# Two cross-attentions, two feed-forward layers: probabilities of the second attention turned by DMA and mixed in bfloat16 parts

### What does this kernel compute?

```python
def _L1_xattn_ref(input_Q, input_K, input_V, Wq, bq, Wk, bk, Wv, bv, Wo):
    Q = _proj(input_Q, Wq, bq)
    K = _proj(input_K, Wk, bk)
    V = _proj(input_V, Wv, bv)
    scores = jnp.einsum('bhqd,bhkd->bhqk', Q, K) / np.sqrt(DK).astype(np.float32)
    attn = jax.nn.softmax(scores, axis=-1)
    context = jnp.einsum('bhqk,bhkd->bhqd', attn, V)
    context = context.transpose(0, 2, 1, 3).reshape(input_Q.shape[0], -1, H * DK)
    return jnp.einsum('bse,de->bsd', context, Wo)
...
x = x + _L0_xattn_ref(ctx_1024, ctx_1024, _layernorm(x, axis=-1), mask_Bx1xSxS2_ik1, ...)
x = x + _L0_ffn_ref(_layernorm(x, axis=-1), ...)
x = x + _L1_xattn_ref(_layernorm(x, axis=-1), ctx_1024, ctx_1024, ...)
x = x + _L1_ffn_ref(_layernorm(x, axis=-1), ...)
```

### What was edited?

The probabilities are no longer transposed on TensorE. ScalarE casts each half (eight heads) of a tile's probabilities to bfloat16 in a new tile `parts_p`, padded to 128 columns a head, GpSimd subtracts to make the low part, and a DMA transpose of 2048 columns turns both parts into `probs_t`. The mix takes three bfloat16 products for each fp32 product of before. In `context` the values are split likewise and stored as two bfloat16 parts, with DVE's biased sum in a buffer of its own. The queue that issues the turns also loads the batches and the first expert's weight chunks, so its program is reordered by tile, and the scratch for descriptors made by software is set to 4096 bytes.

```diff
@@ -157,7 +157,8 @@
         keys = [keys0, sb("keys1", [P, 2, CH[1], BK], BF16)]
-        values = [values0, sb("values1", [P, BLOCKS, CH[1] * P])]
+        biased = sb("biased", [P, 2, CH[1] * P])
+        values1 = sb("values1", [P, BLOCKS, 2, CH[1] * P], BF16)
@@ -165,6 +166,7 @@
+        values_high = sem("values_high"); values_low = sem("values_low")
@@ -210,11 +212,12 @@
                 elif n == 1 and kind == "values" and hi == CH[n] * P:
-                    wait_out(sp, u)
-                    target = values1_out.rearrange("b k n -> (b k) n")
-                    sp.dma_start(target[i * P:i * P + rows_of(i), :], values[1][0:rows_of(i), i, :]
-                                 ).then_inc(stored, 16)
-                    made += 1
+                    sp.wait_ge(values_low, 2 * i + 2)
+                    for a in range(2):
+                        target = values1_out[a].rearrange("b k n -> (b k) n")
+                        sp.dma_start(target[i * P:i * P + rows_of(i), :], values1[0:rows_of(i), i, a, :]
+                                     ).then_inc(stored, 16)
+                        made += 1
             sp.wait_ge(stored, 16 * made)
@@ -230,6 +233,14 @@
             pool.wait_ge(ident_made, 2)
+            made = 0
+            for kind, n, i, lo, hi in products:
+                if n == 1 and kind == "values":
+                    r = rows_of(i)
+                    made += 1
+                    pool.wait_ge(values_high, made)
+                    nc.gpsimd.tensor_tensor(values1[0:r, i, 1, lo:hi], biased[0:r, i % 2, lo:hi],
+                                            values1[0:r, i, 0, lo:hi], ALU.subtract).then_inc(values_low, 1)
@@ -267,6 +278,10 @@
                 if n == 1 and kind == "values":
+                    r = rows_of(i)
+                    wait_out(act, u)
+                    nc.scalar.activation(values1[0:r, i, 0, lo:hi], biased[0:r, i % 2, lo:hi], ACT.Copy
+                                         ).then_inc(values_high, 1)
                     continue
@@ -275,7 +290,7 @@
-                    nc.scalar.activation(values[0][:, i, lo:hi], src[0:KEYS, :], ACT.Copy
+                    nc.scalar.activation(values0[:, i, lo:hi], src[0:KEYS, :], ACT.Copy
@@ -307,7 +322,9 @@
                     dve.wait_ge(product_ready, u + 1)
-                    nc.vector.tensor_tensor(values[1][0:r, i, lo:hi], src[0:r, :], bv_row[0:r, lo:hi], ALU.add
+                    if i >= 2:
+                        dve.wait_ge(values_low, 2 * (i - 2) + lo // 512 + 1)
+                    nc.vector.tensor_tensor(biased[0:r, i % 2, lo:hi], src[0:r, :], bv_row[0:r, lo:hi], ALU.add
                                             ).then_inc(product_low, 1)
@@ -585,8 +602,7 @@
-    QUARTERS = 4
-    PER = H // QUARTERS
+    PER = H // 4
@@ -606,6 +622,7 @@
         total = sb("total", [P, 2, 2, HALF])
+        parts_p = sb("parts_p", [P, 2, 2, HALF, P], BF16)
         bq = sb("bq", [P, CH])
@@ -645,13 +662,14 @@
         query = [wide[i][:, half_way:2 * half_way].rearrange("p (a c n) -> p a c n", a=2, c=CH) for i in range(2)]
-        probs_t = deep[0].bitcast(F32).rearrange("p (t h n) -> p t h n", t=2, h=H)
+        probs_t = deep[0].rearrange("p (t m a h n) -> p t m a h n", t=2, m=2, a=2, h=HALF)
         mixed_t = deep[1][:, 0:MC * D].rearrange("p (t a c n) -> p t a c n", t=2, a=2, c=CH)
         stage = [plan.weights13[:, 0, i, KD - 1, :].bitcast(F32) for i in range(2)]
-        values = plan.raw[0:KEYS, :, :]
+        values = plan.raw[0:KEYS, :, :].rearrange("p b n -> p (b n)").bitcast(BF16).rearrange(
+            "p (b a n) -> p b a n", b=2, a=2)
         above_end = e[0:1, 0, :, :].rearrange("p h n -> p (h n)")[:, 0:SLOTS * (E - 1)].rearrange(
@@ -675,7 +693,9 @@
         exp_done = sem("exp_done"); summed = sem("summed"); inverted = sem("inverted")
-        probs_ready = sem("probs_ready")
+        probs_made = sem("probs_made"); probs_high = sem("probs_high"); probs_low = sem("probs_low")
+        parts_zeroed = sem("parts_zeroed")
+        probs_turned = [sem(f"probs_turned{m}") for m in range(2)]
         unit_ready = sem("unit_ready"); unit_copied = sem("unit_copied"); unit_low = sem("unit_low")
@@ -744,8 +764,6 @@
-            for q in range(QUARTERS if 1 <= step <= NT else 0):
-                place(("flip", step - 1, q), by_dve=False)
@@ -782,7 +800,7 @@
             sp.dma_start(raw_o, w["wo_t"].rearrange("(k p) n -> p k n", p=P)).then_inc(wo_in, 16)
-            for b in range(B):
+            def batch_in(b):
                 if b >= 2:
@@ -790,15 +808,41 @@
                     sp.wait_ge(unit_ready, unit["mix", TPS * (b - 1) - 1, 1] + 1)
-                sp.dma_start(values[:, b % 2, :], w["values"][b]).then_inc(values_in[b % 2], 16)
-            sp.wait_ge(unit_ready, unit["query", B - 1, CH - 1] + 1)
-            sp.wait_ge(scores_ready, 2 * TPS * (B - 1))
-            for n in range(PER13):
+                for a in range(2):
+                    sp.dma_start(values[:, b % 2, a, :], w["values"][a, b]).then_inc(values_in[b % 2], 16)
+
+            def probs_turn(t, m):
+                sp.wait_ge(probs_low, 2 * t + m + 1)
+                if t >= 2:
+                    sp.wait_ge(unit_ready, unit["mix", t - 2, m] + 1)
+                sp.dma_start_transpose(out=probs_t[:, t % 2, m, :, :, :].rearrange("p a h n -> p (a h) n"),
+                                       in_=parts_p[:, m, :, :, :].rearrange("p a h n -> p (a h n)")
+                                       ).then_inc(probs_turned[m], 16)
+
+            def chunk_load(n):
+                if n == 0:
+                    sp.wait_ge(unit_ready, unit["query", B - 1, CH - 1] + 1)
+                    sp.wait_ge(scores_ready, 2 * TPS * (B - 1))
                 if n == EARLY:
                 sp.dma_start(raw_chunk(n), weight_rows(w["w13"], w["w2"], 0, n)).then_inc(chunk_in[n % 2], 16)
+
+            batch_in(0)
+            batch_in(1)
+            for t in range(NT):
+                for m in range(2):
+                    probs_turn(t, m)
+                if t % TPS == 1 and 2 <= t // TPS + 1 < B:
+                    batch_in(t // TPS + 1)
+                if t == SPLIT_AT - 1:
+                    chunk_load(0)
+                    chunk_load(1)
+                if t >= SPLIT_AT:
+                    chunk_load(t - SPLIT_AT + 2)
+            for n in range(EARLY, PER13):
+                chunk_load(n)
             for i in range(SENT):
@@ -808,6 +852,7 @@
             nc.gpsimd.memset(router[:, :, :], 0.0).then_inc(router_zeroed, 1)
+            nc.gpsimd.memset(parts_p[:, :, :, :, :], 0.0).then_inc(parts_zeroed, 1)
             nc.gpsimd.memset(ones_f[:, :], 1.0).then_inc(ones_made, 1)
@@ -853,12 +898,19 @@
+            def probs_rest(t, half):
+                pool.wait_ge(probs_high, 2 * t + half + 1)
+                nc.gpsimd.tensor_tensor(parts_p[:, half, 1, :, 0:KEYS], heads(e[:, t % 2, half, :]),
+                                        parts_p[:, half, 0, :, 0:KEYS], ALU.subtract).then_inc(probs_low, 1)
+
             for step in range(STEPS):
+                for half in range(2 if 1 <= step <= NT else 0):
+                    probs_rest(step - 1, half)
                 for half in range(2 if step < NT else 0):
                     nc.gpsimd.tensor_tensor(now, now, total[:, step % 2, half, :].unsqueeze(2).broadcast_to(
-                        [P, HALF, KEYS]), ALU.mult).then_inc(probs_ready, 1)
+                        [P, HALF, KEYS]), ALU.mult).then_inc(probs_made, 1)
                 if step >= TAIL - 1:
@@ -956,29 +1008,21 @@
-            def flip(t, q):
-                u = unit["flip", t, q]
-                pe.wait_ge(probs_ready, 2 * t + q // 2 + 1)
-                ring_free(u)
-                for c in range(PER):
-                    last = nc.tensor.transpose(bank(u)[0:KEYS, c * P:(c + 1) * P],
-                                               heads(e[:, t % 2, q // 2, :])[:, q % 2 * PER + c, :], core.ident[:, :])
-                last.then_inc(unit_ready, 1)
-
             def mix(t, m):
                 u = unit["mix", t, m]
-                pe.wait_ge(unit_copied, copied[unit["flip", t, 2 * m + 1]])
+                pe.wait_ge(probs_turned[m], 16 * (t + 1))
                 if t % TPS == 0 and m == 0:
-                    pe.wait_ge(values_in[b % 2], 16 * (b // 2 + 1))
+                    pe.wait_ge(values_in[b % 2], 32 * (b // 2 + 1))
                 ring_free(u)
                 for cc in range(PER):
-                    for g in range(HPC):
-                        at = (PER * m + cc) * P + g * DH
-                        last = nc.tensor.matmul(bank(u)[g * DH:(g + 1) * DH, cc * P:(cc + 1) * P],
-                                                values[:, b % 2, at:at + DH],
-                                                probs_t[0:KEYS, t % 2, (2 * m + g) * PER + cc, :],
-                                                start=True, stop=True)
+                    for a, d in PRODUCTS:
```

(37 more changed lines are left out.)

### What does the profiler show before the change?

How to read it: one execution, slowest core, us unless ns; L and a number is a source line. 1 busy time by engine, 2 the same in 40 slices (tenths; PEclk the granted TensorE clock), 3 DMA queues, 4 the chain that set the end, 5 groups by cost and what they waited for, 6 DMA issues and landing times. The chain is left out here.

```text
span 2777.7 us, 43447 instructions
## 1 busy us (share of the span) xinstructions
PE 2369.4 (85%) x14611; PEld 1235.9 (44%) x14791; DVE 1542.1 (56%) x2416; ACT 1036.8 (37%) x1682; POOL 1093.7 (39%) x936
## 2 busy tenths in 40 slices
PE   8799965566666589999999689999999999999991
PEld 5466642222222255555555334444444444444440
DVE  4688879899998556665666742222223222322226
ACT  2355547778887444544455311111111111111110
POOL 0144422677777411233334672042246510561205
PEclk9799986888899789999999789999999999999995
DMA  6400013334444800011011264344355533554527
GB/s 240 138 2 2 2 62 125 125 125 164 168 166 172 300 6 10 11 40 41 36 41 62 107 165 108 64 123 104 89 138 155 133 93 79 148 147 102 138 63 268
DMA packets 340546, 295.99 MB, mean 107 GB/s; under 512 B 249077, under 2 KB 252149, under 8 KB 339909
## 3 DMA queue, kind: packets, MB, share of 16 engines
q1 hardware_dynamic: 317381, 214.58, 26.6%
q0 software_dynamic: 23040, 79.72, 9.0%
HBM read 101.77 MB, written 136.64 MB: 86 GB/s over the span
## 5 line engine op out<-in xcount | busy, mean ns | idle before, releaser
L2145 PE MATMUL e_gate_up<-weights,keys 128*128 x3337 | 745.3, 380 | 20.3 <-issue 16.6
L2209 DVE TENSOR_TENSOR e_mid<-e_gate,e_gate_up 128x512 f32<-128x512 f32 x142 | 97.7, 688 | 764.2 <-ACT e_gate L2184 764.2
L2145 PEld LDWEIGHTS e_gate_up<-weights,keys 128*128 128x128 bf16 x3408 | 334.0, 98 | 419.9 <-issue 19.4
L2158 PE MATMUL e_out<-weights,e_mid_t 128*128 x1668 | 377.5, 379 | 3.5 <-ACT e_y_rows L2192 0.9
L2184 ACT ACTIVATE e_gate<-e_gate_up 128x512 f32<-128x512 f32 x142 | 84.8, 597 | 640.9 <-PE e_gate_up L2145 640.9
L2158 PEld LDWEIGHTS e_out<-weights,e_mid_t 128*128 128x128 bf16 x1704 | 166.7, 98 | 203.2 <-issue 3.7
L1601 PE MATMUL f_out<-f_w,hidden 128*128 128x512 f16 x512 | 141.2, 402 | 100.0 <-ACT hidden L1720 99.4
L860 POOL TENSOR_TENSOR a_e<-a_e,a_total 128x616 f32<-128x616 f32 x64 | 76.5, 1215 | 377.4 <-DVE a_total L1221 377.3
L1532 POOL TENSOR_TENSOR f_shared<-f_shared 128x512 f32<-128x512 f32 x128 | 180.1, 1408 | 100.3 <-DVE f_shared L1832 100.3
L1521 POOL TENSOR_TENSOR hidden<-hidden,f_up_row 128x512 f32<-128x512 f32 x128 | 179.4, 1412 | 86.6 <-ACT f_up_row L1752 86.6
L2043 POOL TENSOR_TENSOR e_token<-e_token 1x1 f32<-1x1 f32 x6 | 1.1, 183 | 506.2 <-PE e_out L2158 506.2
(11 more groups left out here) (295 smaller groups left out, 3854.4 us busy)
## 6 DMA issues: line engine op xcount, KB each, us to landing
sorted_x<-f_zero_row SPq DMA_DIRECT2D x8, 8448.0 KB, 24.3
raw_weights<-in_w POOLq DMA_DIRECT2D x88, 512.0 KB, 4.3
sorted_y<-f_zero_row SPq DMA_DIRECT2D x1, 18176.0 KB, 72.1
sorted_y<-e_y_rows SPq DMA_DIRECT2D x71, 256.0 KB
x<-in_x SPq DMA_DIRECT2D x4, 2048.0 KB, 20.9
out<-x SPq DMA_DIRECT2D x32, 256.0 KB
hidden<-in_w_t SPq DMA_DIRECT2D x1, 4096.0 KB, 18.0
f_shared<-in_w_t SPq DMA_DIRECT2D x1, 4096.0 KB, 13.6
```

The lines of the kernel that those rows point to most:

```text
L2145: last = nc.tensor.matmul(gate_up[half][:, part, :], x_t[:, u, a, k, :], plan.weights13[:, bass.ds(expert % 2, 1), b, k, col:col + 512], s ...
L2158: last = nc.tensor.matmul(out[:, :], mid_t[:, u, j // (MC // 2), a, j % (MC // 2), :], plan.weights2[:, bass.ds(expert % 2, 1), b, j, :], ...
L2209: nc.vector.tensor_tensor(mid[:, half, :], gate[:, half, :], gate_up[half][:, 1, :], ALU.mult).then_inc(mid_made, 1)
```

### How long did it take before?

| | before |
|---|---|
| median of three runs (lowest to highest) | 2756.41 us (2753.48 to 2756.77) |
| profiled execution: span | 2777.7 us |
| busy in it: PE / DVE / ACT / POOL | 2369.4 / 1542.1 / 1036.8 / 1093.7 us |
| scores of the second attention, first to last product | 990.7 to 1526.3 us |
| transposes of the probabilities, first to last | 1002.8 to 1551.1 us |
| experts, from the first product on | from about 1610 us |

### What happened to the run time?

Change in run time: -0.57%.

The median of five runs is 2741.43 us (2737.01 to 2801.73), against 2756.77 us for the kernel before beside it; the ratio is 0.9943, 95% interval 0.9928 to 0.9958. The kernel is about 15 us faster. The run of 2801.73 us, at a granted clock of 0.88 where the others have 0.92, is left out of the ratio. The profiled execution took 2741.0 us.

A forecast was written before the change was run, and what follows sets the result against it. TensorE was taken to bound the second attention: 19 to 45 us saved over 32 tiles, less 3 to 6 us for the last tiles, about 3 us in context and a few us for waits, gave 2732 us, range 2700 to 2775.

The forecast's parts named there:

- TensorE sets the time of the second attention, so the stage shortens by what a tile costs it: Second attention: TensorE, busy 95.45 us of 100, sets the time; the stage shortens by TensorE's tile cost unless probabilities arrive late.
- 32 fp32 products become 96 bfloat16 ones, 2.6 to 3.4 us for 1.97, a balance of 0.6 to 1.4 us a tile: Mix: 2.01 us of transposes removed, products 1.97 us become 2.6 to 3.4; 19 to 45 us less over 32 tiles.
- The second half's turn lands 10 to 14 us into the step, just in time in short steps: Cast, subtract, DMA turn (5 to 7 us) before the mix: just in time in 13.3 us steps, early with projections.
- the strongest way to a loss: Turns take 8 us a half or wait behind scatters; about 2820 us at worst, 2775 if only short steps; slower 0.23.
- The rival: For the high-part-only run: turns and GpSimd's subtract hold short steps; 30 us less or more, at most 2711; no chance given.
- 3 to 6 us for the last tiles: Last tiles of the second attention: nothing covers the new path's latency, so 3 to 6 us come off the gain.
- a wait behind the scatters: Turns wait behind the scatters; TensorE then stands about 2 us more than it saves in each of 32 steps.
- About 3 us at the end of the context stage: End of the context stage: the split of the values follows the last product, taking about 3 us off the gain.

### Why the forecast of a gain held, and which of its steps did not

The main cause. The change takes 2.45 us of TensorE's time from each of the 32 tiles: the sixteen fp32 transposes, 2.0 us, and 0.44 us of the mix, 1.97 to 1.53. That is 78 us, of which the runs show some 15 (2756.77 to 2741.43 us), because the time counts only in steps where TensorE is the limit, and new waits took part of it back. With the time of the transposes alone put back on TensorE the kernel took 2772.66 us, 31 us more: the two steps of a batch that also hold projections grew by 2.2 us each, the first step by 1.5, and the second step of the five batches with all their work did not grow at all.

What ate the gain. In the second step of five batches a chain of the other engines sets the time. ScalarE's normalized rows for the next queries shared two buffers with the rows for the router, and so waited until GpSimd had split the latter; behind that wait stood, in ScalarE's fixed order, the new casts of the probabilities and the copy of the mix, for which DVE and then TensorE waited 3.64 us (1.25 before, when the same buffers were already shared). The step grew from 14.5 us to between 17.1 and 18.6. With two more buffers, and the waits that go with them, it fell to 12.4 us (in one batch 14.1) and the kernel to 2715.22 us, 26 us under the change as it was made. That is the largest single loss, and this run shows its cause. Part of it is TensorE's clock: in these five steps the granted clock was 1.00 before, 0.80 to 0.90 after, and with the buffers apart 1.00 again but for the step of 14.1 us (0.88); TensorE was busy 66.2 us in the five after and 55.8 with the buffers apart, which is 10 of the 25 us between the two.

The account from a second trace of before (2751.1 us; the first, of 2777.7 us, is 27 us longer, for the most part by gaps in the score products that this one lacks) to the trace after (2741.0 us):

| stretch | us |
|---|---|
| up to the first score product of the second attention | +8.6 |
| seven batches: 473.3 to 444.7 us | -28.6 |
| last batch, to its last step | +4.1 |
| last step to the first expert product | +5.8 |
| experts and combination, 1169.4 us in both | 0.0 |
| sum | -10.1 |

By these two traces 68 of the 78 us don't show. The five second steps lose 29.1 of them (16.8 us longer together, where 12.3 less was due), the last batch and the stretch behind it 19.7 (9.9 longer, where 9.8 less was due), the start 8.6, and the other 23 steps of the seven batches 11.0 (45.4 us shorter, where 56.4 was due).

Point by point, the forecast being 2732 us, 25 us less:

- *TensorE sets the time of the second attention, so the stage shortens by what a tile costs it.* Right for the two projection steps of a batch (21.6 to 19.8 and 20.8 to 18.1 us) and mostly for the first (13.3 to 11.4), wrong for the second. The busy share of 95% was an average over steps; it did not say how close the chain of the other engines was behind TensorE in a short step. Besides, it came from a trace with gaps: there the second step, 13.3 us and taken as the shortest, followed a gap and showed no wait, where without gaps it takes 14.5 us with the wait of 1.25; the trace has shorter steps too, of 11 to 12 us.
- *32 fp32 products become 96 bfloat16 ones, 2.6 to 3.4 us for 1.97, a balance of 0.6 to 1.4 us a tile.* This term was mis-sized. The trace of before has two records for each fp32 product of the mix: the loop issues 16 a tile, 512 in all, and the trace counts 1024. So 16 products became 48, and these took 1.53 us, 32 ns each, within the 27 to 35 estimated for one. The mix became cheaper, and the balance was 2.45 us.
- *The second half's turn lands 10 to 14 us into the step, just in time in short steps.* About right: a turn of 2048 columns landed in 4.8 us (4.4 to 7.2, where 8 us a half was the strongest way to a loss), and in four of the five second steps TensorE waited 0.7 to 0.9 us for the second half, in one of them until 14.0 us after the start of the step before. But that wait is not what the step pays for: with the low part neither made nor turned it was gone, and the seven batches took 444.5 us instead of 444.7. The rival, that the turns hold the short steps, fell there.
- *3 to 6 us for the last tiles.* Too little: +4.1 and +5.8 us by the account. There TensorE waited 10.8 and 3.3 us for turns, and with the low part neither made nor turned the kernel was 14 us faster (2727.83 us), with 13 us less in this stretch by its trace. What was late was for the most part not the turn, which the forecast priced, but GpSimd: it made the low part of the last tile 16 us after the cast was done, behind eight scatters and the split of a weight chunk in its fixed order. The forecast had named a wait behind the scatters, but as a loss in every step.
- *About 3 us at the end of the context stage.* The first attention starts 1.8 us later (103.1 to 105.0 us), somewhat less than forecast. Not foreseen was the clearing of the new tile at the start of the second attention, 3.5 us on GpSimd, behind which DVE's statistics stood; it costs about 3 us. Some 4 of the 8.6 us lie in the two stages between, which the change does not touch; the four traces with the change's code reach the first score product 5.4 to 8.6 us later, so this part varies from run to run, and it is not explained.

So the forecast of 2732 us came near by luck, as two errors offset each other: TensorE's saving was taken for 19 to 45 us where it was 78, and the share of it that counts was taken for nearly all.

One part stays open. The smaller scratch alone, in the kernel before, took 2750.69 us (ratio 0.997, 0.9957 to 0.9982) and one of 8192 bytes 2752.6 us (0.9987, 0.9977 to 0.9998). Up to 7 of the 15 us may thus be the scratch's, which nobody forecast; the step lengths in those traces are the same as before. From the last step of the second attention to the first expert product these two traces take 79.8 and 80.2 us, the two traces with the full scratch 82.7 and 84.4, so 2 to 5 us may lie there; with one or two traces each this isn't shown, and the cause stays open.

### What carries over to other kernels?

Where an engine's busy share is an average over unlike steps, cost a saving step by step, and for each short step follow the order of the other engines to the next limit; a buffer shared by two purposes can be that limit, and giving each its own, on top of the change, was worth more here (26 us) than the change itself (15 us). What it is worth without the change was not run. Work moved to an engine with much idle time still stands in that engine's fixed order: look at what waits ahead of it and behind it. Count a loop's instructions in the code before pricing the rows of a trace, since an fp32 product may stand there twice.

### What did the runs show of the hardware?

A GpSimd clearing of 128x4096 bfloat16 elements held short DVE instructions that started beside it and took 0.2 us before. After, at the start of the second attention:

```profile
957.42 3.51 POOL L855 MEMSET a_parts_p<- 128x4096 bf16 x1
...
957.82 3.15 DVE L112 TENSOR_SCALAR norm_tmp<-norm_tmp 128x32 f32<-128x32 f32 x1
957.91 3.08 DVE L113 TENSOR_SCALAR norm_tmp<-norm_tmp 128x32 f32<-128x32 f32 x1
```

In the second trace of before:

```profile
952.17 0.18 DVE L112 TENSOR_SCALAR norm_tmp<-norm_tmp 128x32 f32<-128x32 f32 x1
952.27 0.17 DVE L113 TENSOR_SCALAR norm_tmp<-norm_tmp 128x32 f32<-128x32 f32 x1
```

They end together with the clearing, at about 960.9 us. The Trainium skill, page "SBUF — State Buffer", section "Who interferes with whom", says that a DVE `tensor_scalar` can enter a mode that takes the port pair shared with GpSimd, and that the later of the two then blocks until the first is done; the trace agrees, 3.15 us beside a clearing of 3.51.

TensorE's wait cost more than its length. After it the 24 output products of the second step took 6.45 us at a granted clock of 0.82; in the step ahead, without such a wait, 5.34 us at 1.00. TensorE stood still from about 1324.6 to 1328.3 us, at 1.00 in the window shown; in the 0.9 us after that the granted clock was 0.50, the lower of its two levels (1.2 GHz, against 2.4 GHz at 1.00), so the 0.82 is a mean of both (windows of after, columns as in the first fence):

```profile
1314.20:1319.30 5.10, 5.10 (x26) 2.38 (x25) 4.35 (x8) 4.19 (x8) 3.64 (x4) 1.00 0.68 178
1325.00:1328.00 3.00, 0.00 (x0) 0.00 (x0) 0.54 (x1) 3.00 (x6) 1.58 (x2) 1.00 0.00 0
1329.20:1335.20 6.00, 6.00 (x24) 2.52 (x23) 4.15 (x8) 3.09 (x5) 1.94 (x2) 0.82 0.88 167
```

With the rows in buffers of their own the same products took 5.13 us for 23 of 24 records, at 1.00. So about 1.1 us of that step's gain (6.45 less 5.34) is the clock in the output products alone. It was the mildest of the five second steps: over the whole step the granted clock was 0.90 there and 0.80 to 0.82 in the other four.
